# Attention and mixture of experts: expert work by single sequences instead of by pairs

## The chip, the cores and the metric

The kernel runs on all 8 cores of one Trainium2 chip, each core on 4 of the 32 sequences, with no exchange between cores. The metric is the device time of one execution in microseconds, that of the slowest core.

## The reference

Every token has 128 features; a sequence has 256 tokens. The input is normalised and goes through two branches, whose results are added to it:

```python
xn = _layernorm(x, axis=-1)
x = x + _L0_attn_ref(xn, ...) + _L0_ffn_ref(xn, ...)

# _L0_attn_ref: 16 heads of size 8, causal softmax attention, output product
# _L0_ffn_ref: latent attention (16 heads, 64 = 32 nope + 32 rope), then the experts
x = x + _attention(_rmsnorm(x, w_ln1), Wq, Wkva, Wkvb, Wo)
xn = _rmsnorm(x, w_ln2)
x_out = _moe(xn, ...)
return x + x_out

def _experts(x_flat, Wg, Wu, Wd):
    g = silu(einsum('nc,eci->nei', x_flat, Wg))
    u = einsum('nc,eci->nei', x_flat, Wu)
    return einsum('nei,eic->nec', g * u, Wd)

def _moe(...):      # 8 experts of width 64, two of them chosen, and one shared expert
    shared = mean(_experts(xf, sWg, sWu, sWd), axis=1)
    probs = softmax(xf @ Wgate + expert_bias)
    # the two largest, normalised to sum 1, are the weights comb; the rest is 0
    routed = einsum('ne,nec->nc', comb, _experts(xf, Wg, Wu, Wd))
    return shared + routed
```

All 8 experts are computed for every token, and the weights of those not chosen are zero.

## The kernel before, in words

**Blocks and slots.** The order of each engine is written out by hand. A loop over c = -1 .. NB (NB = 4 sequences of the core) has 12 slots k in each block c; `now` is 12 c + k, and half a slot more in the second half of a slot. In block c TensorE forms the scores of sequence c for the exponentials (`exp_pair`, 6 units for each of the two branches), the scores of sequence c + 1 for the maxima (`max_pair`, read by VectorE in L970), the products with the values (`pv_half`), their transposes (`norm`), and the projections of sequence c + 2 (`prep_*`). ScalarE does the exponentials (L1401) and evicts `pv_half` (`evict`, L1412). In block c + 1, slots 1 to 3, follow `norm(1, c, 1)`, `tail_in` (transposes), `tail_out` (output products), and on VectorE `tail` (L1005), whose first addition writes yy, the input of the experts, in L1014, and the second zz, what the result is added to. GpSimd adds twice more to zz in its own `tail` (L1622) at slot 5. Block 3 has no maxima and no projections left; block 4 = NB has only what is left of sequence 3.

**The experts, before.** They work on pairs: p = 0 for sequences 0 and 1, p = LAST = 1 for 2 and 3. A tile holds 512 tokens. For each pair:
- ScalarE sums the squares (`moe_sq`, L1427), VectorE scales the sum (`moe_ms`), GpSimd raises it to the power -1/2 (`moe_rms`, L1635), VectorE multiplies (`moe_x`, L1028), TensorE transposes (`moe_x`, L577), ScalarE evicts to x2 (L1441), VectorE forms the rest x2lo (L1034), and ScalarE copies for the gate (L1443).
- `moe_gate`: four small products. VectorE picks the two experts in 21 small operations (`moe_route1` to `moe_route5`, L1042 to L1093). `moe_c` transposes their weights, `moe_sel` spreads them over the rows of two experts by a product, ScalarE evicts that (L1461).
- `moe_g(p, f)` and `moe_u(p, f)`: f = 0..3 stands for two experts each (128 rows), f = 4 for the shared one. Each is three products 512 wide (high and low parts), then a tanh (`moe_th`, L1473), two products on VectorE (`moe_hg` L1101, `moe_hu` L1114), and the product with the weights (`moe_h`, L346), mostly on GpSimd.
- Down: of pair 0 feature-major, `moe_d(p, fs)`: five products 512 wide into one bank, ScalarE evicts, `moe_t` transposes, `moe_out` adds. Of the last pair token-major, `moe_y(fs)`: hT is the stationary operand, 20 products 128 wide, no transposes; `moe_end` adds in two halves.

Pair 0 goes through x, gate, g0, u0, g1, u1 in block 2, slots 7 to 11, through the rest but the down products in block 3, and has these in block 4, slots 0 to 3, among the last of the attention. Pair 1 goes through everything behind the loop (from L828 on for TensorE).

**Banks and waits.** `claim` (L216) gives a task one of the psum banks: the three of MISC, or from `now >= 12 * (NB + 1)` on all eight. `arrived` waits for a bank's result, `released` for its reader. Every engine works strictly in its written order; a wait holds all that is behind it. In block NB GpSimd does, at slot 5, `moe_rms(LAST)` and then `tail`:

```python
if k == 5 and before:
    if c == NB:
        moe_rms(LAST)
    tail(c - 1)
```

Of the kernel before, what the change touches and what calls it, by code (L numbers as in the profile page):

```python
# [18 lines left out]
S = 256  # L19
# [37 lines left out]
def build(nc, I, out, NB):  # L57
    with ExitStack() as ctx:
# [70 lines left out]
        x2T = aT[:, 0:512]  # L129
# [4 lines left out]
        hT = sb("hT", [128, 5, 512])  # L134
# [6 lines left out]
        rs = sb("rs", [128, 12, 4])  # L141
        ct2 = sb("ct2", [128, 512], F32R)
        chi = sb("chi", [128, 4, 8], F32R)
        bv, dT = th[0], th[1]
# [41 lines left out]
        s_bv, s_qz, s_end = sem("s_bv"), sem("s_qz"), sem("s_end")  # L186
# [5 lines left out]
        folds = hT[:].rearrange("p f t -> p (f t)")[:, 0:1152]  # L192
# [11 lines left out]
        TH = (0, 1, 3, 4, 2)  # L204
# [9 lines left out]
        LAST = NB // 2 - 1  # L214

        def claim(w, now, hold, *task):  # L216

            free = ends if now >= 12 * (NB + 1) else ends[:3]
            i = free.index(min(free))
            assert ends[i][0] <= now, task  # L220
            ends[i] = now + hold, len(use)
            use[task] = i, turns[i]
            if turns[i]:
                w.wait_ge(s_free[i], turns[i])
            elif i >= 3:
                w.wait_ge(*ATTENTION[i - 3])
            turns[i] += 1
            return BANKS[i], s_full[i]
# [106 lines left out]
        def moe_th_tile(p, f):  # L335

            return PT[f - 2][:, 0] if p == LAST and 2 <= f < 4 else th[f % 2][:]

        def moe_c_tile(p, f):
            return PT[f - 2][:, 1] if p == LAST and f >= 2 else cbs[f % 2][:]  # L340

        def moe_h(e, w, p, f, done=None):

            released(w, "u", f, p)
            released(w, "sel", f, p)
            e.tensor_tensor(hT[:, f, :], moe_th_tile(p, f), moe_c_tile(p, f), ALU.mult).then_inc(done or s_h, 1)  # L346
# [24 lines left out]
        def _(e):  # L371
# [198 lines left out]
            xx = [x2[:], x2lo[:]]  # L570

            def moe_x(p):

                bk, f = claim(w, now, 0, "mx", p)
                w.wait_ge(s_x2, p + 1)
                for i in range(4):
# [3 lines left out]
            def moe_gate(p):  # L580

                bk, f = claim(w, now, 0 if p == LAST else 0.5, "gate", p)
                released(w, "mx", p)
                w.wait_ge(s_wp, REST)
                for i in range(4):
# [3 lines left out]
            def moe_c(p):  # L589

                bk, f = claim(w, now, 0, "ct", p)
                w.wait_ge(s_cm, p + 1)
                cc = rt[:, 9:11].rearrange("p a i x -> p (a i x)").rearrange("p (i x) -> p i x", i=4)
                for i in range(4):
                    t = e.transpose(bk[0:16, 128 * i:128 * i + 128], cc[:, i, :], ident)
                t.then_inc(f, 1)

            def moe_sel(p, f):

                bk, s = claim(w, now, 0, "sel", f, p)  # L600
                released(w, "ct", p)
                w.wait_ge(s_wp, REST)
                mm(bk[:], selr[:, f, :], ct2[:], True, True).then_inc(s, 1)

            def moe_g(p, f):

                bk, s = claim(w, now, 0, "g", f, p)
                w.wait_ge(s_wb, WGU)
                w.wait_ge(s_xl, p + 1)
                mm3(bk[:], [wgs[:, u, 128 * f:128 * f + 128] for u in range(2)], xx, True, True).then_inc(s, 1)  # L610

            def moe_u(p, f):

                bk, s = claim(w, now, 0, "u", f, p)
                mm3(bk[:], [wus[:, u, 128 * f:128 * f + 128] for u in range(2)], xx, True, True).then_inc(s, 1)

            def moe_d(p, fs):

                if fs[0] == 4:
                    wd[0] = claim(w, now, 3, "wd", p)  # L620
                    w.wait_ge(s_wp, REST)
                    released(w, "g", 4, p)
                bk, s = wd[0]
                for f in fs:
                    M = 128 if f < 4 else 64
                    if f < 4:
                        w.wait_ge(s_h, 4 * p + f + 1)
                    t = mm(bk[:], wds[0:M, f, :], hT[0:M, f, :], f == 4, f == 3)
                if fs[-1] == 3:
                    t.then_inc(s, 1)  # L630

            wd = [None]

            def moe_t(p):

                bk, f = claim(w, now, 0, "mt", p)
                released(w, "wd", p)
                for i in range(4):
                    t = e.transpose(bk[:, 128 * i:128 * i + 128], dT[:, 128 * i:128 * i + 128], ident)
                t.then_inc(f, 1)  # L640

            def moe_y(fs):

                if fs[0] == 4:
                    y[:] = claim(w, now, 1, "y")
                    w.wait_ge(s_wp, REST)
                bk, done = y
                for f in fs:
                    M = 128 if f < 4 else 64
                    if f == 2:  # L650
                        w.wait_ge(s_h, 4 * LAST + 1)
                    elif f < 4:
                        w.wait_ge(s_h3, (1, 2, None, 3)[f])
                    else:
                        released(w, "g", 4, LAST)
                    for i in range(4):
# [1206 lines left out]
```

## Time and profile before

| | us |
|---|---|
| median of 3 runs | 222.71 |
| lowest and highest | 220.46, 225.16 |
| time of the profiled execution | 220.62 |
| its span, slowest core (7) | 218.8 |
| spans of the eight cores | 216.9 to 218.8 |
| mean granted TensorE clock of the eight cores | 0.929 to 0.945 |

The profile is of one execution on its slowest core. The span runs from the first to the last instruction; the time has 1.8 us more around it. PE is TensorE, DVE is VectorE, ACT is ScalarE, POOL is GpSimd. A granted clock of 1.00 is 2.4 GHz, of 0.50 is 1.2 GHz. A matmul's duration in the timeline includes its way through the pipeline, so that neighbours overlap; the chain counts each from where the one before it left off. A 32-bit product shows as two records for each instruction.

### The profile page before, as it was taken

The page shows a single profiled execution, that of the slowest core. Times are in us where ns is not written, and L with a number is a line of the kernel's source. Part 1 is how long each engine was busy: PE and PEld are TensorE (multiplying, and loading weights), DVE is VectorE, ACT ScalarE, POOL GpSimd, SP SyncE. Part 2 cuts the span into 40 slices and gives each one's busy share as a digit, 9 for nine tenths or more (in the row PEclk, how much of TensorE's full clock was granted, in tenths as well). Part 3 has the DMA queues.
Part 4 walks back from the last instruction along what each step waited for, and adds up shares of the span by engine and source line. Part 5 has one row for each costly group of instructions (what it writes and reads, how often), then busy time and mean ns, then how long its engine had stood idle before and what let it go on. Part 6 is the DMA issues. An engine that isn't in the chain of part 4 may idle for free.

```text
span 218.8 us, 5193 instructions; the slowest of 8 cores (216.9 to 218.8 us)
## 1 busy us (share of the span) xinstructions
PE 181.2 (83%) x2168; PEld 134.1 (61%) x2168; DVE 147.1 (67%) x310; ACT 94.8 (43%) x150; POOL 75.7 (35%) x91
## 2 busy tenths in 40 slices
PE   0558395966499999899999897999999999929993
PEld 0447374734387765688766676667676665517783
DVE  6699889697478876877775676676943222146982
ACT  2221225013355255557354547445496763232440
POOL 8479409289053386036054202100002413050020
PEclk9999859699679999999999999999999999995699
DMA  5962983200812300920320750000000000001001
GB/s 118 293 200 62 235 201 85 60 2 3 249 49 59 89 7 19 232 48 20 85 47 3 185 112 3 4 2 3 0 9 0 3 0 4 0 0 51 0 1 48
DMA packets 18440, 14.19 MB, mean 65 GB/s; under 512 B 6112, under 2 KB 14752, under 8 KB 18416
## 3 DMA queue, kind: packets, MB, share of 16 engines
q1 hardware_dynamic: 16560, 10.44, 18.8%
q10 hardware_dynamic: 1728, 3.15, 6.0%
q8 instruction: 17, 0.28, 0.6%
q0 software_dynamic: 128, 0.26, 0.4%
q14 instruction: 7, 0.06, 0.1%
HBM read 3.68 MB, written 0.52 MB: 19 GB/s over the span
## 4 chain that ended last, share of the span: by engine, by line
PE 57%; DVE 19%; issue 7%; ACT 6%; POOL 6%; ACTq 2%; DMA 2%; POOLq 1%; DVEq 0%
PE ps L376 16%; PE psm L376 14%; PE pse L376 13%; PE psv L376 8%; DVE R L970 6%; ACT PT L1401 3%; PE ps L473 3%; ACTq L326 2%; DMA xs<-in_x 2%; POOL tc_ L262 1%; POOL pB L267 1%; DVE tc_ L941 1%; ACT OT L1412 1%; POOL xn L1618 1%; DVE tc_ L262 1%
## 5 line engine op out<-in xcount | busy, mean ns | idle before, releaser
L970 DVE TRANSPOSE_TENSOR_REDUCE R<-psm 128x32 f32<-128x1024 f32 x42 | 52.3, 1246 | 24.9 <-PE psm L376 24.8
L1401 ACT ACTIVATE PT<-pse 128x1024 f32<-128x1024 f32 x42 | 43.1, 1025 | 28.6 <-PE pse L376 25.8
L376 PE MATMUL psm<-qsB,ks 63*128 63x512 f32 (+1 forms) x144 | 22.8, 423 | 1.3 <-DVE R L970 1.3
L376 PE MATMUL pse<-qsB,ks 64*128 64x512 f32 (+1 forms) x144 | 23.3, 428 | 0.0
L376 PE MATMUL pse<-identb,maskb 64*128 64x256 bf16 x128 | 13.2, 286 | 7.1 <-ACT PT L1401 5.1
L1412 ACT ACTIVATE OT<-psv 128x512 f32<-128x512 f32 x16 | 9.6, 600 | 15.8 <-PE psv L376 15.8
L1628 POOL TENSOR_TENSOR zz<-zz,yy 128x256 f32<-128x256 f32 x4 | 2.9, 728 | 37.4 <-DVE zz L1015 37.4
L376 PE MATMUL ps<-xs,wqx 128*128 128x256 f32 x72 | 12.6, 322 | 2.6 <-DVE wqx L1138 2.6
L376 PEld LDWEIGHTS psm<-qsB,ks 63*128 63x128 f32 (+1 forms) x144 | 12.2, 186 | 3.9 <-DVE R L970 1.7
L376 PE MATMUL psm<-identb,maskb 64*128 64x256 bf16 x128 | 13.2, 286 | 1.5 <-DVE R L970 1.4
L376 PEld LDWEIGHTS pse<-qsB,ks 64*128 64x128 f32 (+1 forms) x144 | 11.8, 188 | 2.8 <-issue 1.1
L376 PEld LDWEIGHTS ps<-xs,wqx 128*128 128x128 f32 x72 | 10.6, 218 | 4.4 <-DVE xs L913 2.8
L376 PEld LDWEIGHTS pse<-identb,maskb 64*128 64x128 bf16 x128 | 3.7, 95 | 15.5 <-ACT PT L1401 9.1
L252 POOL TENSOR_TENSOR ts_<-ts_,pA 128x512 f32<-128x512 f32 x3 | 3.5, 1158 | 27.5 <-DVE pA L920 27.5
L997 DVE RECIPROCAL rden<-ps 128x16 f32<-128x16 f32 x16 | 3.8, 240 | 13.2 <-PE ps L473 13.0
L376 PE MATMUL psv<-PT,vB 128*17 128x128 f32 x384 | 12.0, 274 | 0.0
L376 PE MATMUL psv<-PT,vA 128*9 128x128 f32 x384 | 12.0, 273 | 0.0
L376 PEld LDWEIGHTS psv<-PT,vB 128*17 128x17 f32 x384 | 9.8, 97 | 2.6 <-issue 1.7
L1373 ACT ACTIVATE pB<-tc_ 128x1024 fp32r<-128x1024 f32 x4 | 4.2, 1058 | 15.8 <-POOL tc_ L262 13.9
L473 PE MATMUL ps<-first,OT 128*128 128x128 f32 x64 | 10.0, 279 | 1.2 <-ACT OT L1412 1.2
L376 PEld LDWEIGHTS psv<-PT,vA 128*9 128x9 f32 x384 | 9.7, 91 | 1.3 <-issue 0.4
L376 PE MATMUL psm<-qsA,ksA 62*128 62x128 bf16 (+1 forms) x192 | 10.2, 227 | 0.3 <-DVE R L970 0.3
(256 smaller groups left out, 390.4 us busy)
## 6 DMA issues: line engine op xcount, KB each, us to landing
qsB<-pB ACTq DMA_DIRECT2D x12, 256.0 KB, 5.0
qsB<-pB SPq DMA_DIRECT2D x12, 256.0 KB, 4.6
qsA<-pA SPq DMA_DIRECT2D x22, 64.0 KB, 2.0
ksA<-pA SPq DMA_DIRECT2D x22, 64.0 KB, 2.0
tables<-in_tables SPq DMA_DIRECT2D x1, 640.0 KB, 9.6
hT<-in_folds SPq DMA_DIRECT2D x1, 576.0 KB, 8.4
xs<-in_x SPq DMA_DIRECT2D x2, 256.0 KB, 6.7
pB<-in_Wxk SPq DMA_DIRECT2D x1, 384.0 KB, 6.1
```

Source lines behind the costliest of these rows:

```text
L252: e.tensor_tensor(rA[:], fA[:], pA[:, 0], ALU.subtract).then_inc(s_ra, 1)
L262: e.tensor_tensor(tc_[:, :, a], tc_[:, :, a], ts_[:, :, a], ALU.add).then_inc(s_tr, 1)
L267: e.tensor_tensor(pB_lo[:, 2:6], rot, pB_hi[:, 2:6].bitcast(F32), ALU.subtract).then_inc(s_pb2, 1)
L326: e.dma_start(qsB[s][64 * i + k:64 * i + 64:ROWS_B].bitcast(F32), pB[:, k, i].bitcast(F32)).then_inc(done, 16)
L376: return e.matmul(o, l, r, start=start, stop=stop, skip_group_check=True)
L473: t = e.transpose(bk[:, c:c + 128], OT[n % 2][:, 256 * a + 128 * qt:256 * a + 128 * qt + 128], ident)
L970: e.tensor_reduce(red, max_bank(b, u)[:].rearrange("p i (c q) -> p (i c) q", q=32), AX.X, ALU.max, apply_transpose=True).then_inc(s_mr, 1)
L997: step(e.reciprocal(rd, v[:, :, :, d]))
L1373: e.activation(pB_hi[:, 2:6], rot, ACT.Copy).then_inc(s_pb1, 1)
L1401: e.activation(PT[g % 4], exp_bank(b, u)[:], ACT.Exp, scale=(8.0 ** -0.5, 0.125)[br]).then_inc(s_pt, 1)
L1412: e.activation(OT[n % 2][:], PV[:], ACT.Copy).then_inc(s_ot, 1)
L1628: step(e.tensor_tensor(z, z, y, ALU.add))
```

## The change

The experts work on one sequence s of 256 tokens at a time, LAST is NB - 1 = 3, and two column blocks f share one tile of 512: `moe_g(s, h)` and `moe_u(s, h)` with h = 0, 1 hold f = 2h and 2h + 1 in the halves of a bank, h = 2 is the shared expert. Each half is three products 256 wide, so a group is six. `moe_h` works on a tile of both. All down products are token-major in `moe_y(s, t)`, five for each half t of the sequence. `moe_d`, `moe_t`, ScalarE's `moe_d` and `moe_end` are gone. The small tiles (x2, ct2, hT) have a half for even and one for odd sequences. `claim` gives all banks from slot 2 of block NB on. Each sequence has its own store.

Order: sequence s has x, gate, g0, u0 in slots 7 to 10 of block s + 1, and the rest in block s + 2: weights and shared expert in slot 0, sel0 1, g1 2, u1 3, sel1 4, down in 7 and 8. Sequence 3 has everything behind the loop.

```diff
-        LAST = NB // 2 - 1
+        LAST = NB - 1
...
-            free = ends if now >= 12 * (NB + 1) else ends[:3]
+            free = ends if now >= 12 * NB + 2 else ends[:3]
...
+        def moe_h(e, w, s, h, done):
+
+            released(w, "u", h, s)
+            released(w, "sel", h, s)
+            if s >= 2:
+                arrived(w, "y", s - 2)
+            e.tensor_tensor(hT[:, s % 2, 2 * h:2 * h + 2, :], th[h][:].rearrange("p (f t) -> p f t", f=2), cbs[h][:].rearrange("p (f t) -> p f t", f=2),
+                            ALU.mult).then_inc(done, 1)
...
+            def moe_g(s, h):
+
+                bk, done = claim(w, now, 0, "g", h, s)
+                w.wait_ge(s_wb, WGU)
+                w.wait_ge(s_xl, s + 1)
+                for j in range(2 if h < 2 else 1):
+                    f = 2 * h + j
+                    t = mm3(bk[:, 256 * j:256 * j + 256], [wgs[:, u, 128 * f:128 * f + 128] for u in range(2)], [own_half(x, s) for x in (x2, x2lo)], j == 0, True)
+                t.then_inc(done, 1)
...
+            def moe_y(s, t):
+
+                if t == 0:
+                    y[:] = claim(w, now, 1.5, "y", s)
+                    released(w, "g", 2, s)
+                    h = (s_h, s_h3)[s == LAST]
+                    w.wait_ge(h, 2 if s == LAST else 2 * s + 2)
+                bk, done = y
+                for f in (4, 0, 1, 2, 3):
                     M = 128 if f < 4 else 64
+                    m = mm(bk[:, 128 * t:128 * t + 128], hT[0:M, s % 2, f, 128 * t:128 * t + 128], wds[0:M, f, :], f == 4 and t == 0, f == 3)
+                if t == 1:
+                    m.then_inc(done, 1)
```

TensorE's order in the loop (s1: 1 <= c < NB, s2: 2 <= c <= NB) and behind it:

```diff
+                    if k == 9:
+                        if s1:
+                            moe_g(c - 1, 0)
...
+                    if k == 0 and s2:
+                        moe_c(c - 2)
+                        moe_g(c - 2, 2)
...
+                        if s2:
+                            moe_sel(c - 2, 0)
                     if k == 2:
+                        if c == NB:
+                            moe_g(c - 2, 1)
                         if before:
                             tail_in(c - 1)
...
+                        if s2 and body:
+                            moe_g(c - 2, 1)
                     if k == 3:
+                        if c == NB:
+                            moe_u(c - 2, 1)
+                            moe_sel(c - 2, 1)
                         if before:
                             tail_out(c - 1)
...
                     if k == 7:
+                        if s1:
+                            moe_x(c - 1)
...
+                        if s2:
+                            moe_y(c - 2, 0)
                     if k == 8:
+                        if s1:
+                            moe_gate(c - 1)
+                        if s2:
+                            moe_y(c - 2, 1)
...
                     if k == 10:
...
+                        if s1:
+                            moe_u(c - 1, 0)
             now = 12 * (NB + 1)
             moe_x(LAST)
+            moe_gate(LAST)
             moe_g(LAST, 0)
-            moe_gate(LAST)
             moe_u(LAST, 0)
+            moe_g(LAST, 2)
             moe_g(LAST, 1)
             moe_u(LAST, 1)
...
             moe_c(LAST)
...
+            moe_y(LAST, 0)
+            moe_y(LAST, 1)
```

VectorE (the last block and behind the loop), ScalarE and GpSimd:

```diff
                     if k == 3:
+                        if c == NB:
+                            moe_hg(c - 2, 1)
+                            moe_hu(c - 2, 1)
                         if before:
                             tail(c - 1)
...
+                    if k == 11 and s1:
+                        moe_route5(c - 1)
             moe_ms(LAST)
             moe_x(LAST)
+            if NB > 1:
+                moe_out(LAST - 1)
             moe_xlo(LAST)
+            moe_route1(LAST)
             moe_hg(LAST, 0)
             moe_route2(LAST)
+            moe_route3(LAST)
             moe_hu(LAST, 0)
             moe_route4(LAST)
             moe_route5(LAST)
+            moe_hg(LAST, 2)
+            moe_hg(LAST, 1)
             moe_hu(LAST, 1)
             moe_h(e, w, LAST, 0, s_h3)
             moe_h(e, w, LAST, 1, s_h3)
+            moe_out(LAST)
```

```diff
                     if k == 2:
                         if before:
                             tail(c - 1)
...
+                        if s2:
+                            moe_sel(c - 2, 0)
+                    if k == 3 and s2:
+                        moe_th(c - 2, 1)
```

```diff
                     if k == 3:
...
+                        if s2:
+                            moe_h(e, w, c - 2, 0, s_h)
...
                     if k == 6:
+                        if s1:
+                            moe_rms(c - 1)
+                        if s2:
+                            moe_h(e, w, c - 2, 1, s_h)
```

## Rows read from the trace of the kernel before

**Rows 1.** The page of the slowest core: busy time, share, instructions

```profile
PE 181.2 (83%) x2168; PEld 134.1 (61%) x2168; DVE 147.1 (67%) x310; ACT 94.8 (43%) x150; POOL 75.7 (35%) x91
```

**Rows 2.** Busy of PE, PEld, DVE, ACT, POOL by stretch; granted clock, DMA

```profile
122.00:152.00 30.00, 27.70 (x448) 20.38 (x444) 20.80 (x44) 15.65 (x26) 2.63 (x4) 1.00 0.25 54
152.00:190.00 38.00, 37.27 (x471) 24.52 (x467) 14.55 (x36) 23.80 (x36) 6.59 (x6) 1.00 0.01 3
190.00:219.00 29.00, 20.77 (x104) 16.96 (x103) 17.04 (x41) 8.11 (x18) 4.07 (x4) 0.82 0.07 19
```

**Rows 3.** Waits of TensorE, 122 to 152 us: total, times, longest

```profile
PE pse L376 <- ACT PT L1401: 1.1, 3, 0.7
```

**Rows 4.** The chain that ended last: start us, us, what

```profile
102.35 0.91 PE ps L376 x6
...
144.86 1.82 PE ps L376 x11
...
148.66 0.89 PE ps L376 x3
...
168.21 0.42 PE ps L376
...
200.58 2.76 PE pse L376 x6
...
207.25 1.40 PE psm L376 x6
...
213.45 2.06 PE ps L376 x16
```

**Rows 5.** Timeline of TensorE: start us, us, instructions

```profile
187.24 1.02 PE L376 MATMUL ps<-hT,wds 128*128 128x512 f32 x2
```

**Rows 6.** Timeline of VectorE at the end of block 2

```profile
155.93 1.25 DVE L970 TRANSPOSE_TENSOR_REDUCE R<-psm 128x32 f32<-128x1024 f32 x1 [0.30 <-PE psm L376]
...
157.28 0.18 DVE L1090 CAST chi<-rt 128x32 fp32r<-128x32 f32 x1
...
157.59 0.18 DVE L1093 TENSOR_TENSOR rt<-rt,chi 128x32 f32<-128x32 f32 x1
157.69 0.68 DVE L1101 SCALAR_TENSOR_TENSOR th<-th,ps 128x512 f32<-128x512 f32 x1
```

**Rows 7.** Timeline of all engines, 182 us to the end

```profile
182.60 1.02 ACT L1401 ACTIVATE PT<-psm 128x1024 f32<-128x1024 f32 x1 [1.53 <-PE psm L376]
...
186.80 0.60 PE L473 MATMUL ps<-first,OT 128*128 128x128 f32 x4
...
191.54 0.42 DVE L1014 TENSOR_TENSOR yy<-ps,xn 128x256 f32<-128x256 f32 x1 [3.38 <-PE ps L376]
...
192.97 1.02 POOL L1635 TENSOR_TENSOR rs<-rs,half 128x4 f32<-128x4 f32 x1 [7.44 <-DVE rs L1020]
...
194.02 1.21 DVE L1028 TENSOR_TENSOR th<-yy,rs 128x512 f32<-128x512 f32 x1 [1.13 <-POOL rs L1635]
194.76 1.05 POOL L1630 TENSOR_TENSOR zz<-zz,crow 128x256 f32<-128x256 f32 x1
...
198.87 1.71 PE L376 MATMUL psm<-gw,aT 128*128 128x8 f32 x8
199.11 0.60 ACT L1473 ACTIVATE th<-psm 128x512 f32<-128x512 f32 x1 [1.11 <-PE psm L376]
...
215.54 0.76 DVE L1127 TENSOR_TENSOR zz<-ps,zz 128x256 f32<-128x256 f32 x2 [1.59 <-PE ps L376]
```

**Rows 8.** Timelines of VectorE and GpSimd in blocks 2 and 3

```profile
139.68 0.65 DVE L1028 TENSOR_TENSOR th<-yy,rs 128x512 f32<-128x512 f32 x1
...
169.91 1.28 POOL L346 TENSOR_TENSOR hT<-th,cbs 128x512 f32<-128x512 f32 x1 [2.53 <-ACT cbs L1461]
```

**Rows 9.** Busy time and granted clock by stretch in the tail

```profile
196.00:198.00 2.00, 0.57 (x1) 0.50 (x2) 1.29 (x2) 1.17 (x2) 0.00 (x0) 0.50 0.00 0
...
206.00:208.00 2.00, 2.00 (x11) 1.49 (x11) 1.97 (x4) 1.59 (x3) 0.00 (x0) 0.94 0.00 0
```

More of the change, by code:

```diff
@@ L568, in tail_out, with moe_x, moe_gate @@
                 t.then_inc(f, 1)
[L570 to L576, printed above, removed]
+            def moe_x(s):
+                bk, f = claim(w, now, 0, "mx", s)
+                w.wait_ge(s_x2, s + 1)
+                for i in range(2):
                     t = e.transpose(bk[:, 128 * i:128 * i + 128], th[0][:, 128 * i:128 * i + 128], ident)
                 t.then_inc(f, 1)
-            def moe_gate(p):
-                bk, f = claim(w, now, 0 if p == LAST else 0.5, "gate", p)
-                released(w, "mx", p)
+            def moe_gate(s):
+                bk, f = claim(w, now, 0 if s == LAST else 0.5, "gate", s)
+                released(w, "mx", s)
@@ L584, in moe_gate @@
                 w.wait_ge(s_wp, REST)
-                for i in range(4):
+                for i in range(2):
                     t = mm(bk[:, 8 * i:8 * i + 8], x2T[:, 128 * i:128 * i + 128], gw[:], i == 0, True)
                 t.then_inc(f, 1)
[L589 to L595, printed above, removed]
-                t.then_inc(f, 1)
@@ L612, in moe_u @@
[L612 to L624, printed above, removed]
-                    M = 128 if f < 4 else 64
[L626 to L656, printed above, removed]
-                        c = slice(128 * i, 128 * i + 128)
-                        t = mm(bk[:, c], hT[0:M, f, c], wds[0:M, f, :], f == 4 and i == 0, f == 3)
-                    if f == 3:
-                        t.then_inc(done, 1)
+            def moe_c(s):
+                bk, f = claim(w, now, 0, "ct", s)
+                w.wait_ge(s_cm, s + 1)
+                for i in range(2):
+                    t = e.transpose(bk[0:16, 128 * i:128 * i + 128], CC[:, i, :], ident)
+                t.then_inc(f, 1)
@@ L1705, in _ @@
                         gp_rlo(e, w, n2)
-            moe_h(e, w, LAST, 2)
         @block.sync
@@ L1754, in _ @@
             for c in range(-1, NB + 1):
[L1755 to L1756 removed]
+                n1, n2 = c + 1, c + 2
+                even, soon = c % 2 == 0, c + 2 < NB
                 for k in range(12):
[L1758 to L1759 removed]
                     if k == 6 and soon and c >=  -1:
```

474 lines of the change are left out of this document (181 added, 293 removed).

## Prediction

> **What bounds the kernel now.** I read the page first [rows 1]: TensorE is busy for 83% of the span and VectorE for 67%. An average over the span hides the stages, so the table by stretches comes next [rows 2]. The reader is to see that from 122 us to 190 us TensorE stands still for only 30.00 - 27.70 = 2.3 us and 38.00 - 37.27 = 0.7 us: there the kernel is as long as TensorE's list of work. From 190 us on it is busy for 20.77 of 29 us and its granted clock is 0.82. The table of waits [rows 3] says who ends most of the small gaps of 122 to 152 us: ScalarE's softmax exponentials. In the tail, from the last addition yy at 191.54 us on, a chain through VectorE, GpSimd, ScalarE and TensorE decides [rows 7], and more than a third of that tail runs at the half clock, 1.2 GHz of 2.4 [rows 9]. So two questions decide this change: what it adds to TensorE's list ahead of the last exponential (E, ending at 183.6 us [rows 7]), and how long the chain from yy (T, 191.54 us) to the end becomes.
>
> **TensorE's list.** I price each task at the full clock from the chain and the timeline [rows 4, 5, 7]. A group of three products 512 wide costs 0.89 us, gate and one such group 1.82 us, four transposes 0.60 us (186.80 us in rows 7), a selection 0.42 us, one down product 512 wide 1.02 us, eight token-major down products 128 wide 2.06 us, so 0.26 us each. A group of six products 256 wide, which the changed code uses, stands in the trace already for the projections: 0.91 us, so 0.15 us each. The same arithmetic therefore costs nearly the same in either form, and I count the narrowing at 0 to 0.1 us a group.
> Where the traces set 0.15 us for a 256-wide product, the Trainium skill's page "TensorE: Matmul & The Clock Gate", section "Back-to-back issue gap", has the spacing of warm matmuls follow their width, about 0.11 us at 256; by it alone a group of six would cost 0.65 us. Rows 4 do not agree with that for these operands.
>
> One sequence in the new form costs: transposes of x 0.3, gate 0.44 (half of 1.82 - 0.93), four groups 4 x 0.91 = 3.64, shared group (three narrow) 0.5, transposes of the weights 0.3, two selections 0.84, ten down products 2.6. That is 8.6 us. Before, the pair of sequences had, ahead of E, x 0.6, gate and g0 1.82, seven groups 6.2 less 0.3 where they follow each other directly, shared group included 0.9, weights 0.6, four selections 1.7: 11.5 us. After, ahead of E stand sequences 0 and 1 whole and the first half of sequence 2 (x, gate, g0, u0 = 0.3 + 0.44 + 0.91 + 0.91 = 2.56): 2 x 8.6 + 2.6 = 19.8 us. Added: 8.3 us. It is the down projections of two sequences, which stood behind E, and the first half of a third sequence, which stood in the tail.
>
> What hides it: of the idle 3.0 us in rows 2, the gaps behind an exponential or an eviction in block 2 (about 1.2 us) and one behind an eviction in block 3 (0.5 us) lie where a new task now stands. I take -1.7; bounds 0 and -3.0.
> What it stalls: moe_c of sequence 1 now sits right behind the first exponential's scores of block 3, and waits for moe_route5, which VectorE does behind the last maximum of block 2. In rows 6 that maximum takes 1.25 us and the routing behind it ends 1.85 us after the maximum began, while TensorE has only some 0.6 us of scores to do. That wait, in order, holds all of TensorE: 1.2 us. The added routing on VectorE in block 1 (21 small operations of 0.18 us, some 0.2 us each with the step between them [rows 6], two 512-wide products of 0.69 us [rows 6]) fits into a stretch where VectorE has room, but for the last two units: 0.3 us. Sum +1.5; bounds 0 and +4 (VectorE behind by a unit in blocks 1 and 2 each).
> E moves by 8.3 - 1.7 + 1.5 = **+8.1 us**.
>
> **From E to T.** Before, two 512-wide down products stood ahead of the last pv_half, which could have begun 0.8 us earlier (1.02 each, started 1.2 us before the exponential's end), and one more (1.02) ahead of the norm, where ScalarE's eviction alone (0.6) would have held it: 0.8 and 0.3 us come back. Against that, VectorE now does moe_hg and moe_hu of sequence 2 ahead of yy, and they wait for a tanh that ScalarE does behind an eviction and a selection. From the start of norm (186.80 [rows 7]): norm 0.6, selection 0.35, group 0.91, six transposes 0.9, then ScalarE 0.6 (second eviction) + 0.6 (selection) + 0.6 (tanh [rows 7]), VectorE 2 x 0.69 = 1.4 [rows 6]: T is 5.96 us behind it instead of 191.54 - 186.80 = 4.74. Net 1.2 - 0.8 - 0.3 = **+0.1 us**; bounds -1.1 and +2. The freed psum banks (all eight from this point on) cost nothing, as their last users are done.
>
> **From T to the end.** Before, 218.8 - 191.54 = 27.3 us. After, only 256 tokens are left, which shortens each step; but one thing is put in the way. At c = NB TensorE has moe_y of sequence 2 ahead of moe_x(LAST), and moe_y waits for both halves of moe_h(2). The second of these is on GpSimd behind moe_rms(LAST) and the two additions of tail. Queued behind TensorE's wait: everything of sequence 3. Step by step, from T: pow ends at 2.45 and the second addition at 4.27, as before [rows 7]; moe_h 1.28 [rows 8] to 5.6; moe_y(2), ten products. TensorE has then stood still for 6 us, and in rows 7 and 9 a shorter such stretch with two small groups in it left it at half clock at 196 to 206 us, where six wide products take 2.76 us, against 1.40 us at 207 us [rows 4]. So 2.6 us at the full clock, 5.1 us at the ratio of these rows; I take 4.4, as the low end needs a clock that this stillness does not touch: to 10.1. Transposes 0.4, then ScalarE, VectorE's x2lo and ScalarE's copy at 0.4 each (256 wide, like yy in rows 7), and with hand-over the gate 0.85 (half of 1.71 [rows 7]): to 12.6. Then VectorE is the chain, in its order: route1 1.3; it waits for g0 (1.5 at half clock) and its tanh to 14.9; hg 0.7, route2 and 3 1.5, hu 0.7, route4 and 5 1.5, the shared half 0.85, hg and hu 1.4, both moe_h 1.3: to 22.9. Ten down products 2.6, last addition 0.4 (0.42 us for 256 wide [rows 7]), store about 2.3: 28.3. Net **+1.0 us**. Without the wait for moe_y(2) the transposes could begin at 3.1 and not at 10.1; that is the 7 us on which the halved tail is lost.
> Two of the old costs go: moe_x took 1.21 us in the tail beside GpSimd and 0.65 us in block 2 [rows 7, 8], and the product on VectorE beside GpSimd's moe_h goes the same way. The Trainium skill's "GPSIMD Engine Reference", section "1. Specifications", says that GpSimd shares its SBUF interfaces with VectorE when that has two SBUF inputs; these rows agree. The last moe_h are both on VectorE now, with GpSimd at rest.
>
> **Sum.** 8.1 + 0.1 + 1.0 = +9.2 us on the profiled execution's 220.6 us (span 218.8 and 1.8 around it): 229.8 us. Its time is 2.1 us under the median of the three runs shown (222.7), which reach from 220.5 to 225.2; I round up and say 230.0. The likeliest case's own range is 226 to 235.
>
> **Rivals.**
> - The halved tail wins (not slower). Place: GpSimd's moe_h(2) and moe_y(2) at the head of the tail. If TensorE finds the product ready, moe_x(LAST) follows at T + 3.1 (pow, then moe_x 0.65), the gate ends at T + 5.0, and VectorE's chain of 10.3 us, 2.6, 0.4 and 2.3 us follow: 20.6 us instead of 27.3. With +8.2 before T that is 220.6 + 1.5 = 222.1. It decides where moe_y(2) is done by T + 7.5 instead of 10.1 (227.2 us), and wholly where moe_h(2) ends by T + 0.5. For it: the work itself is halved. Against: GpSimd's program order, with pow and two additions that end 4.27 us after T in rows 7.
> - TensorE has more room than it seems: its busy time is modelled, and the added work vanishes in part. At the bound of rows 2 and no new stall, E moves by 5.3 and the clock is back at once in the tail (y(2) at 2.6, gate and g0 short by 1.1: -2.9): 220.6 + 5.3 + 0.1 - 1.9 = 224.1. For it: waits on ScalarE in rows 3. Against: the chain runs through TensorE almost without issue time.
> - Narrow products at half the price of wide ones (the spacing by width): 81 of them ahead of the end's chain at 0.15 - 0.116 us (half of 0.23) = -2.8: 227.0. Against: all groups of six in rows 4's stretch cost 0.8 to 0.9 us.
> - VectorE becomes the bound in blocks 1 and 2: 20.80 us of 30 are taken in block 2 [rows 2], and routing now comes in every block. The stall bound of +4 and as much again where GpSimd's pow (1.02 us) delays rope: 220.6 + 9.2 + 4 = 234.
> - It doesn't do what it says: the last experts stay 512 wide. Excluded by the diff.
>
> **Chances.** Forecast (226 to 235 without a named rival) 0.55; VectorE bound 0.12; more room 0.13; halved tail 0.15; narrow products 0.05. I leave 0.1 on either side: 222.5 to 235.5. A change under 2% (4.45 us) can't be told from none for this kernel. Faster by more, under 218.3: 0.06, where the halved tail and the room in the body come together (222.1 less 2.8 and some more). Within: 0.22, the rest of the halved tail, most of more room, half of the narrow products. Slower, over 227.2: 0.72.
>
> **What would show it.** Right: the last exponential ends near 192 us; TensorE's idle in the middle no larger than 3 us; a gap of about 6 us on TensorE between tail_out and moe_y(2), ended by GpSimd's moe_h; moe_y(2) at granted clock 0.5; the last addition some 26 us after the last yy. Wrong: an exponential's end before 188 us (the added work was hidden), moe_x(LAST) within 4 us of yy (the rival), or waits of TensorE on VectorE over 4 us in blocks 1 and 2.

## The result and the profile after

The change makes the kernel slower: 261.18 us, the median of 6 runs (255.61 to 264.02), against 221.16 us for the kernel before (median of 6). The ratio is 1.165, with a 95% interval from 1.158 to 1.173, or some +37 us. This ratio, like those below, leaves out the executions in a slower state (the cores of one die over 1% longer at a lower clock, or a time over 1.5% above the fastest), which here are four of the six, the profiled one among them. The forecast was 230.0 us, at most 235.5. The sign was right and the size was not: +9 us were foreseen, about four times as much came. The profiled execution took 255.61 us with a span of 253.6 us; it is the fastest of the six, so what follows explains its own +35 us (253.6 against 218.8).

The page of the slowest core, its busy line, the granted clock in 40 slices of 6.34 us and TensorE's busy tenths over them, to be held against [rows 1]:

```profile
PE 195.4 (77%) x2256; PEld 150.9 (60%) x2256; DVE 155.7 (61%) x360; ACT 95.6 (38%) x159; POOL 77.2 (30%) x94
...
PE   0664868649999889979868698799569878817955
...
PEclk9999589797999999997995779979999999965575
```

TensorE's busy time grew by 14 us and the span by 35, so TensorE now stands still where it did not. The table by stretches shows it (columns as in [rows 2], the kernel after):

```profile
122.00:152.00 30.00, 22.90 (x288) 17.54 (x288) 13.70 (x29) 10.86 (x20) 4.23 (x6) 0.77 0.26 55
152.00:190.00 38.00, 30.55 (x384) 22.30 (x379) 18.89 (x52) 15.41 (x23) 3.22 (x3) 0.96 0.03 6
190.00:219.00 29.00, 24.80 (x358) 19.45 (x356) 11.97 (x40) 14.94 (x26) 3.40 (x4) 1.00 0.02 6
219.00:253.60 34.60, 22.03 (x101) 19.14 (x99) 12.36 (x38) 6.96 (x18) 4.64 (x5) 0.63 0.03 8
```

From 122 to 190 us it was busy for 64.97 of 68 us before [rows 2] and is busy for 53.45 now. VectorE and ScalarE are busy for less of that stretch than before too, so none of the three is the bound. The engines wait for each other, and the table of waits names for what. TensorE, 105 to 215 us, the kernel after (us in total, times, longest):

```profile
PE ps L377 <- ACT aT L1380: 5.1, 3, 2.3
PE ps L377 <- DVE hT L1064: 4.7, 2, 2.5
PE ps L377 <- ACT cbs L1397: 2.7, 2, 1.6
PE ps L377 <- DVE th L1059: 2.5, 1, 2.5
PE ps L593 <- DVE rt L1052: 2.0, 2, 1.2
PE pse L377 <- ACT PT L1340: 1.2, 4, 0.7
```

The first five, 17.0 us together, have no counterpart in the kernel before, where all of TensorE's waits from 105 to 184 us came to 3.3 us. Only the fifth stood in the forecast. The second, third and fourth are of a kind that the forecast did not look at: TensorE does not wait for an operand, but for a psum bank. One of them in the timeline of 130 to 133 us:

```profile
131.57 0.41 DVE L1062 SCALAR_TENSOR_TENSOR hT<-hT,ps 64x256 f32<-64x256 f32 x1
...
132.01 0.42 DVE L1064 TENSOR_TENSOR hT<-hT,ps 64x256 f32<-64x256 f32 x1
...
132.49 0.80 PE L377 MATMUL ps<-ct,selr 128*128 128x256 f32 x2 [2.49 <-DVE hT L1064]
```

The selection (`selr`) reads nothing of `hT`. It writes the bank in which the shared expert's gate and up products lie until VectorE's second product at 132.01 us has read them. During the attention only three banks are open to such tasks, `claim` hands them out in turn, and some of the experts' tasks had come to lie three claims apart. Followed through the code, g2, sel0, g1 and u1 of sequence 0 all get one bank, in slots 0, 1, 2 and 3 of block 2, and g2, sel0, g1 and sel1 of sequence 1 all get one, in slots 0, 1, 2 and 4 of block 3: each a slot or two behind the one before, whose result is still being read. In the kernel before, one bank also went from the shared group to sel0, g2, sel2 and sel3, but over slots 3 to 11 of block 3, and its trace has no such wait.

What the chip does with that differs by core. The cores of the same execution (span, mean granted clock):

```profile
core 0: 252.4 us, clock 0.888
core 1: 248.4 us, clock 0.900
...
core 6: 253.6 us, clock 0.882
```

Cores 1 and 6 have the same waits of 2.5, 2.5 and 1.2 us between 125 and 150 us. The windows of that stretch (busy times as above, then the granted clock):

```profile
125.00:150.00 25.00, 17.65 (x302) 13.88 (x306) 13.28 (x28) 11.47 (x21) 4.07 (x5) 1.00 0.27 59
...
125.00:150.00 25.00, 18.27 (x231) 14.27 (x226) 9.62 (x20) 7.87 (x17) 2.91 (x4) 0.73 0.30 64
```

The upper is core 1, the lower core 6: on core 6 the clock was at half from 132 to 141 us, from the end of the first of these waits on, and it did 231 instead of 302 products in the same time. Core 1 has its fall later: granted clock 0.77 from 175 to 190 us, where core 6 has 1.00. Worked out from the granted clock of such windows (0.91, 0.73 and 0.93 in the 70 us from 105 to 175 us; 0.77 in 15 us), core 6 spent some 20 us of its blocks at half clock and core 1 some 7. Core 0, on the same die as core 1 and with the same waits, spent some 17 us there (0.86, 0.93 and 0.77 from 125 to 190 us), and its span is 4.0 us longer than core 1's; so this is no matter of one die, and another execution, of 258.37 us, has spans from 248.1 to 256.6 us over both. On core 6 the chain of work has the group u1 of six products 256 wide at 1.65 us (granted clock 0.50 from 146 to 148 us); at full clock the gate's four small products and such a group together take less:

```profile
113.16 1.42 PE ps L377 x10
...
146.08 1.65 PE ps L377 x6
```

The last exponential ends at 214.2 us on core 6 and at 208.7 to 209.5 us on cores 1 to 3, which fell for the shorter time; E was 181.8 to 183.6 us before. So E moved by some 26.5 us on cores 1 to 3 and by 31 us on the slowest.

The tail, T at 222.26 us, timeline of the kernel after, to be held against [rows 7]:

```profile
222.26 0.42 DVE L967 TENSOR_TENSOR yy<-ps,xn 128x256 f32<-128x256 f32 x1
...
224.41 0.93 DVE L982 TENSOR_TENSOR th<-yy,rs 128x256 f32<-128x256 f32 x1 [0.80 <-POOL rs L1554]
225.14 0.78 POOL L1549 TENSOR_TENSOR zz<-zz,crow 128x256 f32<-128x256 f32 x1
225.88 1.26 POOL L346 TENSOR_TENSOR hT<-th,cbs 128x512 f32<-128x512 f32 x1
...
227.19 5.52 PE L377 MATMUL ps<-wds,hT 64*128 64x128 f32 x20 [5.62 <-POOL hT L346]
...
232.51 0.63 PE L576 MATMUL ps<-first,th 128*128 128x128 f32 x2
...
234.65 0.99 PE L377 MATMUL psv<-gw,aT 128*128 128x8 f32 x4 [1.51 <-ACT aT L1380]
...
245.33 5.49 PE L377 MATMUL psm<-wds,hT 64*128 64x128 f32 x20 [1.94 <-DVE hT L346]
...
250.86 0.42 DVE L1077 TENSOR_TENSOR zz<-psm,zz 128x256 f32<-128x256 f32 x1 [5.68 <-PE psm L377]
```

Here the forecast's picture is on the chip, step by step: a gap of 5.62 us that GpSimd's moe_h ends, moe_y(2) at half clock (5.5 us for the ten products of both halves, of which each shows as two records), the transposes at T + 10.25, the last addition at T + 28.6 where some 26 were forecast. The tail is 31.3 us long instead of the 28.3 forecast, mainly since moe_y(3) ran at half clock as well.

### The profile page after: what moved, and what is told of

Same layout as the page of the kernel before. It is cut to its first block, busy times and chain, and to the rows that moved or that the text cites. A ratio compares the mean times of both kernels' runs of the same rounds, so it can differ in the third digit from the quotient of the medians.

```text
span 253.6 us, 5453 instructions; the slowest of 8 cores (248.1 to 253.6 us)
## 1 busy us (share of the span) xinstructions
PE 195.4 (77%) x2256; PEld 150.9 (60%) x2256; DVE 155.7 (61%) x360; ACT 95.6 (38%) x159; POOL 77.2 (30%) x94
## 4 chain that ended last, share of the span: by engine, by line
PE 57%; DVE 21%; ACT 10%; issue 6%; POOL 2%; ACTq 1%; DMA 1%; POOLq 0%; DVEq 0%
PE ps L377 17%; PE psm L377 13%; PE pse L377 12%; PE psv L377 9%; DVE R L923 6%; ACT PT L1340 4%; PE ps L474 2%; ACTq L327 1%; DMA xs<-in_x 1%; ACT OT L1351 1%; DVE tc_ L894 1%; DVE th L1059 1%; DVE x2lo L988 1%; ACT aT L1380 1%; PE ps L576 1%
## 5 line engine op out<-in xcount | busy, mean ns | idle before, releaser
L346 POOL TENSOR_TENSOR hT<-th,cbs 128x512 f32<-128x512 f32 x6 | 7.6, 1274 | 67.6 <-ACT cbs L1397 44.7
L377 PE MATMUL psm<-qsB,ks 63*128 63x512 f32 (+1 forms) x144 | 23.9, 439 | 1.3 <-DVE R L923 1.3
L377 PE MATMUL pse<-qsB,ks 64*128 64x512 f32 (+1 forms) x144 | 24.8, 452 | 0.0
L377 PE MATMUL pse<-identb,maskb 64*128 64x256 bf16 x128 | 13.9, 299 | 6.3 <-ACT PT L1340 3.8
L377 PE MATMUL ps<-wds,hT 128*128 128x128 f32 (+1 forms) x60 | 11.9, 348 | 5.6 <-POOL hT L346 5.6
L377 PEld LDWEIGHTS psm<-qsB,ks 63*128 63x128 f32 (+1 forms) x144 | 13.0, 198 | 4.0 <-DVE R L923 1.7
L377 PE MATMUL psm<-identb,maskb 64*128 64x256 bf16 x128 | 13.8, 298 | 1.3 <-DVE R L923 1.1
L377 PEld LDWEIGHTS pse<-qsB,ks 64*128 64x128 f32 (+1 forms) x144 | 12.6, 199 | 2.9 <-issue 0.8
L377 PEld LDWEIGHTS ps<-wds,hT 128*128 128x128 f32 (+1 forms) x60 | 9.6, 234 | 7.3 <-POOL hT L346 5.8
L377 PE MATMUL psv<-PT,vA 128*9 128x128 f32 x384 | 12.7, 284 | 0.2 <-ACT PT L1340 0.2
```

The lines of the kernel that those rows point to most:

```text
L346: e.tensor_tensor(hT[:, s % 2, 2 * h:2 * h + 2, :], th[h][:].rearrange("p (f t) -> p f t", f=2), cbs[h][:].rearrange("p (f t) -> p f t", f=2),
L377: return e.matmul(o, l, r, start=start, stop=stop, skip_group_check=True)
```

## The experiments

The theory: TensorE's list is as long as forecast, and what E moved beyond those 8 us (26 to 31 in all) comes from the order in which the change put the tasks, through psum banks and one late eviction. A rival: the new forms cost more than they seem to, the 256-wide groups or the token-major down products. A second rival: VectorE's and ScalarE's added work. The first four kernels change the kernel after in one thing each, e1 to e3 only in order and e4 by added work. "After" in an expectation is the changed kernel. E and T are read on all eight cores.

**e1, the order of the tail.** The first half of sequence 3 stands ahead of moe_y(2):

```diff
@@ TensorE, c = NB
-                        if s2:
+                        if s2 and body:
                             moe_y(c - 2, 0)
@@ TensorE, the end
             moe_u(LAST, 0)
+            moe_y(LAST - 1, 0)
+            moe_y(LAST - 1, 1)
@@ VectorE, the end
-            if NB > 1:
-                moe_out(LAST - 1)
...
             moe_route5(LAST)
+            moe_out(LAST - 1)
```

> In the last block TensorE leaves moe_y of sequence 2 out of the loop and does moe_x, gate, g0 and u0 of sequence 3 first, then moe_y of sequence 2; VectorE adds its result behind route5. Theory A (TensorE's written order is what holds the tail: it stood 5.6 us for GpSimd's moe_h): moe_x follows within 3.5 us of the last yy, the way from yy to the end falls from 31.3 to 25 us or less, and the time by about 6 us. Rival (the tail is held by VectorE's own list, and the freed time returns as waits for it): under 2 us gained.

Measured: 254.41 us, ratio 1.148 (1.140 to 1.155), so about 4 us gained where 6 were expected. On the slowest core (7) T is at 222.87 us and the tail 26.7 us long: 4.6 us less than after, and not the 25 us or less of the expectation; moe_y(2) still runs at the half clock, only elsewhere. Its TensorE timeline:

```profile
226.00 0.69 PE L576 MATMUL ps<-first,th 128*128 128x128 f32 x2 [3.82 <-DVE th L984]
...
231.88 5.52 PE L377 MATMUL psm<-wds,hT 64*128 64x128 f32 x20
```

The transposes come at T + 3.1, as the rival "halved tail" of the prediction had them. The tail then falls just below that of before (27.3).

**e2, ScalarE's two moves of moe_x one slot earlier.** The change had moved them behind slot 7's exponential:

```diff
-                    if k == 8 and s1:
+                    if k == 7 and s1:
                         moe_x(c - 1)
```

> ScalarE evicts x of a sequence in slot 7 as before the change, not in slot 8 behind another exponential. Theory A (TensorE's waits ahead of the gate in blocks 1 to 3, 1.4 + 1.4 + 2.3 us, come from this slot): they go, the last exponential ends about 4 to 5 us earlier, and the time falls by as much or more where the clock gains too. Rival (they are the length of the chain transposes, eviction, x2lo, copy, whatever the slot): under 1.5 us gained.

Measured: 251.70 us, ratio 1.130 (1.119 to 1.142). The last exponentials end at 204.6 to 208.3 us on the eight cores (after: 208.7 to 214.2). Its waits of TensorE show which one went, and that the others stayed:

```profile
PE ps L377 <- DVE hT L1064: 4.7, 2, 2.5
PE ps L377 <- ACT cbs L1397: 2.5, 2, 1.3
PE ps L377 <- DVE th L1059: 2.5, 1, 2.5
...
PE ps L377 <- ACT aT L1380: 0.7, 2, 0.4
```

The wait for the gate's operand fell from 5.1 to 0.7 us and the end of the exponentials by some 4 to 6 us. This wait is one on an operand, and one slot of a written order made it.

**e3, the shared expert's group at the end of the block before.** Thus its bank is free long before the selection asks for it:

```diff
@@ TensorE
                     if k == 0 and s2:
                         moe_c(c - 2)
-                        moe_g(c - 2, 2)
+                    if k == 11 and s1:
+                        moe_g(c - 1, 2)
@@ VectorE: moe_hg(c - 2, 2) from slot 1 to slot 0
@@ ScalarE: moe_th(c - 2, 2) from slot 1 to slot 0
```

> The shared expert's group moves from slot 0 of the next block to slot 11, its tanh and its two products on VectorE to slot 0. Theory A (moe_sel of the first half waits 2.5 and 2.2 us only because it takes the psum bank of the shared group; it reads nothing of it): both waits go or fall under 0.5 us, the last exponential ends 4 us earlier or more. Rival (TensorE is then held by the next wait of the same chain of VectorE): the sum of TensorE's waits on VectorE in blocks 2 and 3 stays, under 1.5 us gained.

Measured: 247.82 us, ratio 1.115 (1.108 to 1.122); the last exponentials at 202.4 to 206.3 us. The row "DVE hT" of 4.7 us is gone from the waits, and "ACT aT" is as before it:

```profile
PE ps L377 <- ACT aT L1381: 5.1, 3, 2.3
PE ps L377 <- DVE th L1060: 2.5, 1, 2.5
PE ps L377 <- ACT cbs L1398: 2.5, 2, 1.3
```

E fell by 6 to 8 us where the wait measured 4.7 us. The rest fits the clock, which nobody tested apart: on core 4, the slowest, it is now 0.91, 0.93 and 0.93 in the stretches from 105 to 175 us, and on core 5, the fastest, 1.00, where cores 5 and 6 of the kernel after had 0.91, 0.73 and 0.93.

**e4, products that nobody reads, in TensorE's idle time of the tail.** 20, 5 and 8 products 512 wide into free banks, on top of the reference's work:

```diff
+            def fill(n, task):
+                bk, f = claim(w, now, 0, "fill", task)
+                for i in range(n):
+                    t = mm(bk[:], wus[:, 0, 0:128], wgs[:, 0, 0:512], True, True)
...
@@ behind tail_out at c = NB: fill(20, 0); behind moe_x(LAST): fill(5, 1); behind moe_sel(LAST, 1): fill(8, 2)
```

> Only the tail: 20 products of weights by weights, whose result is not read, between tail_out and moe_y of sequence 2, 5 ahead of the last gate, 8 ahead of the last moe_y. Theory A (the half clock costs here what its rows say): moe_y of sequences 2 and 3 fall from 5.3 and 5.5 us to about 2.6 each, the gate from 0.85 to 0.45, and the time from the last yy to the end by 5.5 to 7 us. Rival (the chain over VectorE hides it, or the filling itself delays): under 2 us gained.

Measured: 254.74 us (252.96 to 261.05), three runs that give no ratio. The tail is 27.7 to 27.9 us on all cores, 3.5 less than after, between the 5.5 to 7 of the theory and the 2 of its rival. moe_y(2) now runs at the full clock:

```profile
224.21 4.82 PE L377 MATMUL ps<-wgs,wus 128*128 128x512 f32 x20
230.19 3.05 PE L377 MATMUL ps<-wds,hT 64*128 64x128 f32 x20 [1.16 <-POOL hT L346]
...
240.90 0.58 PE L593 MATMUL psv<-first,rt 128*16 128x128 f32 x2 [2.13 <-DVE rt L1065]
```

So the half clock costs this tail 2.5 us in moe_y(2) (5.52 against 3.05). But the gain stops where TensorE begins to wait for VectorE's routing (2.13 us): behind the gate VectorE's own list is the chain, and TensorE's speed counts only ahead of it and behind it.

**e5, the three orders together** (e1, e2 and e3).

> The edits of e1, e2 and e3 together, no filling. Theory A (the order written out by hand and the psum banks cost the time): they add up, about -4.5 for each of e1 and e2 and -7 for e3 from the changed kernel: 241 to 245 us, with TensorE's waits on moe_hg of the half 1 and on the eviction of sel0 left. Rival (waits only move): above 246 us.

Measured: 237.35 us, ratio 1.069 (1.059 to 1.079), E at 195.8 to 200.4 us. That is below the 241 to 245 expected, and the waits did not only move. Against the ratio of 1.165, the three alone had taken off 0.018, 0.035 and 0.051, which makes 0.103, and together they take off 0.096: within their intervals they add up. On core 0 what remains of the bank chain is two kinds of hand-over:

```profile
PE ps L377 <- DVE th L1062: 2.5, 1, 2.5
PE ps L377 <- ACT cbs L1399: 2.5, 2, 1.3
```

**e6, these two as well.** ScalarE evicts the first selection ahead of the tail's work; u1 and the second selection come one slot later on TensorE, with their readers:

```diff
@@ TensorE: moe_u(c - 2, 1) from slot 3 to 4, moe_sel(c - 2, 1) from slot 4 to 5
@@ VectorE: moe_hu(c - 2, 1) from slot 4 to 5
@@ ScalarE: moe_sel(c - 2, 1) one slot later, and
                     if k == 2:
+                        if s2:
+                            moe_sel(c - 2, 0)
                         if before:
                             tail(c - 1)
...
-                        if s2:
-                            moe_sel(c - 2, 0)
```

> As e5; besides, ScalarE evicts sel0 ahead of tail's evictions in slot 2, TensorE does u1 in slot 4 and sel1 in slot 5 instead of 3 and 4, VectorE moe_hu in slot 5 and ScalarE sel1 in slot 6. Theory A: the waits on the eviction of sel0 (1.2 and 1.3 us) and on moe_hg (2.5 us) go, and the last exponential ends 4 to 6 us earlier than in e5. Rival (yy comes later by ScalarE's 0.6 us in every block, and the next in-order wait takes over): under 1.5 us gained on e5.

Measured: 230.79 us, ratio 1.034 (1.020 to 1.049). E is at 191.7 to 193.4 us on all cores. The waits of TensorE, slowest core, 105 to 192 us:

```profile
PE ps L593 <- DVE rt L1055: 0.9, 1, 0.9
PE ps L377 <- ACT cbs L1399: 0.8, 2, 0.5
PE ps L377 <- ACT aT L1382: 0.7, 2, 0.4
PE ps L377 <- DVE th L1062: 0.5, 1, 0.5
```

With 2.9 us of these waits left, E stands where the forecast had it (near 192), and the granted clock is 1.00 from 105 to 190 us on all eight cores. From a ratio of 1.165 to 1.034, the same work in another order is worth some 29 us. The second rival, VectorE's and ScalarE's added work, is out with it: all of that work is still there.

**e7 and e10, the new forms alone, in the kernel before.** e7 makes the down projections of pair 0 token-major; e10 makes each experts' group of three 512-wide products six 256-wide ones:

```diff
@@ e7
-                    t = mm(bk[:], wds[0:M, f, :], hT[0:M, f, :], f == 4, f == 3)
+                    for i in range(4):
+                        q = slice(128 * i, 128 * i + 128)
+                        t = mm(bk[:, q], hT[0:M, f, q], wds[0:M, f, :], f == 4 and i == 0, f == 3)
@@ e10
-                mm3(bk[:], [wgs[:, u, ...] for u in range(2)], xx, True, True).then_inc(s, 1)
+                for i in range(2):
+                    t = mm3(bk[:, 256 * i:256 * i + 256], [wgs[:, u, ...] for u in range(2)], [x[:, 256 * i:256 * i + 256] for x in (x2, x2lo)], i == 0, True)
+                t.then_inc(s, 1)
```

> The kernel before with one part of the change: the down products of pair 0 token-major (20 narrow ones instead of five wide ones, an eviction and four transposes). By the rows of the trace 20 x 0.26 = 5.2 us of TensorE against 5 x 0.95 + 0.6 = 5.4: no change that can be measured, within 1 us of the kernel before. Rival (token-major down products are a cost of the change of their own): slower by 2 us or more.

> The kernel before with one part of the change: each group of three products 512 wide of the experts becomes six products 256 wide into the same bank. By the rows a group costs 0.91 instead of 0.89 us, and where groups follow each other directly 0.91 instead of 0.70: 0 to 1.5 us slower in all. Rival (narrow products are a cost of the change of their own, 0.15 us each instead of half of 0.23, 108 of them: 3.7 us, and more at the half clock): slower by 3 us or more.

Measured: e7 222.38 us, ratio 1.001 (0.996 to 1.005); e10 221.74 us, ratio 1.000 (0.994 to 1.005). To within some 1 us neither form costs anything. This rival is out. The same group g0 in both timelines of TensorE at full clock, first in the kernel before (three products) and then in e10 (six, core 0), each with the next task's first row:

```profile
152.96 0.48 PE L376 MATMUL ps<-x,wgs 128*128 128x512 f32 x1
153.27 0.40 PE L376 MATMUL ps<-x2lo,wgs 128*128 128x512 f32 x1
...
153.83 0.39 PE L376 MATMUL pse<-identb,maskb 64*128 64x256 bf16 x4
```

```profile
151.30 0.36 PE L376 MATMUL ps<-x,wgs 128*128 128x256 f32 x1
...
151.62 0.40 PE L376 MATMUL ps<-x,wgs 128*128 128x256 f32 x2
151.86 0.28 PE L376 MATMUL ps<-x2lo,wgs 128*128 128x256 f32 x1
...
152.19 0.39 PE L376 MATMUL pse<-identb,maskb 64*128 64x256 bf16 x4
```

Inside a group the wide products start 0.24 us apart (153.27, then 153.51 us) and the narrow ones 0.12 us (two from 151.62 to 151.86 us); at both ends stands a hand-over of 0.2 to 0.3 us, and the group takes TensorE 0.87 us in the one form and 0.89 in the other.

**e8 and e9, unread products in the tail of the kernel before and of e6.** e8 adds 7, 5 and 6 such products to the kernel before, and opens all eight banks from slot 3 of block NB on instead of from its end; e9 adds 12, 5 and 6 to e6:

```diff
@@ e8
-            free = ends if now >= 12 * (NB + 1) else ends[:3]
+            free = ends if now >= 12 * NB + 3 else ends[:3]
...
+                        if c == NB:
+                            fill(7, 0)
@@ e9
+                        if c == NB:
+                            fill(12, 0)
```

> The kernel before with 7 + 5 + 6 products whose result is not read, behind the last tail_out, behind moe_t and ahead of the last g0; all psum banks are free from slot 3 of the last block. If the half clock of the tail costs what its rows say (17 wide products at 0.46 instead of 0.23 us and a gate at 1.7 instead of 0.9), the way from the last yy to the end falls by 3 to 5 us. Rival (VectorE's list is the bound of the tail as soon as TensorE is faster): under 1.5 us.

> e6 with products whose result is not read: 12 behind the last tail_out, 5 ahead of the last gate, 6 ahead of the last moe_y. In e4 these won 3.5 us of the tail, of which moe_y of sequence 2 was a part that is hidden now. Theory A: the way from the last yy to the end falls from 23.4 to 25.9 us in e6 to 20 to 22, and the time to 222 to 225 us. Rival (VectorE's list is the bound, as in e8): under 1 us gained on e6.

Measured: e8 220.82 us, ratio 0.997 (0.993 to 1.001), against a gain of 3 to 5 us expected: a miss. Its TensorE waits, from 190 us on, say why:

```profile
PE ps L595 <- DVE rt L1107: 2.3, 1, 2.3
```

TensorE was faster and then waited 2.3 us for VectorE's routing: most of the old tail is bound by VectorE's list. On the two cores with a granted clock of 1.00 from 193 to 218 us (0 and 6) the tail is 25.8 us, 1.5 less than the 27.3 of before; on the six with 0.92 or 0.93 there it is 27.3 us still. e9 took 224.84 us, ratio 1.014 (1.007 to 1.021), and its tail 21.3 us (core 3: T 199.19, span 220.5), against 23.4 to 26.5 in e6. Both down projections run at full clock, core 3:

```profile
206.38 3.08 PE L377 MATMUL pse<-wds,hT 64*128 64x128 f32 x20
...
214.60 3.05 PE L377 MATMUL ps<-wds,hT 64*128 64x128 f32 x20 [0.57 <-DVE hT L346]
```

In the halved form the clock gained 2.1 us of tail or more on every core. That VectorE's shorter list is the reason fits these rows and is not tested apart.

**e11, moe_y(1) out of the body.** e9 with the down projection of sequence 1 behind the last tail_out, in place of ten of the unread products:

```diff
                         if c == NB:
-                            fill(12, 0)
+                            moe_y(LAST - 2, 0)
+                            moe_y(LAST - 2, 1)
+                            fill(2, 0)
...
-                        if s2 and body:
+                        if c == 2:
                             moe_y(c - 2, 0)
```

> e9 with the down products of sequence 1 moved from slots 7 and 8 of block 3 to the place behind the last tail_out, where TensorE stands still, in the place of 10 of the 12 filling products; its addition and its store follow. Theory A (up to the last exponential the kernel is as long as TensorE's list, and 2.6 us of that list fit into the gap of the tail): the last exponential ends 2 to 2.6 us earlier than in e9 (191.4 to 193.1 us on seven cores), the tail stays at 21 to 22 us, the time is 221 to 223 us. Rival (the addition on VectorE ahead of x2lo, and the smaller gap, give it back): under 0.7 us gained on e9.

Measured: 223.06 us (11 runs), ratio 1.004 (1.001 to 1.007); E at 188.7 to 190.7, some 2.6 us earlier than on most cores of e9; T at 196.0 to 198.0, tail 21.1 to 21.3 us. The time is at the upper end of the 221 to 223 expected. The best version of the new tiling thus reaches the kernel before and does not pass it: its tail is 6 us shorter, its T 6 us later.

## Why the prediction was wrong, by its own steps

**TensorE's list, +8.3 us ahead of E: held, with one price read wrongly.** e10 and e7 put the two forms at a ratio of 1.000 and 1.001. Gate and one group of six measured 1.42 us at full clock in the changed kernel (0.44 + 0.91 forecast). e11 took one sequence's down products, 2.6 us in the forecast, out from ahead of E, and E came some 2.6 us earlier. But a 256-wide product does not cost 0.15 us, as the forecast made it by dividing 0.91 by six: the products start 0.12 us apart, and the rest of the 0.91 is hand-over, which a group of three wide ones has too. The price of a group holds, that of a product does not. The Trainium skill's "TensorE: Matmul & The Clock Gate", section "Back-to-back issue gap", has the spacing follow the width; the rows of e10 and of the kernel before agree with it (0.12 and 0.24 us), and where the prediction reads rows 4 as against it, it is the reading that is wrong.

**What hides it, -1.7 us: too much, within its bounds.** Of the 3.3 us of waits of before, 2.2 us on core 6 and 3.0 us on core 1 remain as rows that are not of the new kind, so 1.1 and 0.3 us were filled.

**What it stalls, +1.5 us with bounds 0 and +4: this step failed.** 17.0 us of new waits stand there (core 6; 16.7 on core 1). The one that was foreseen, moe_c behind the routing, came at the size foreseen, twice (1.2 and 0.8 us). Missed were:
- ScalarE's moe_x one slot later, 5.1 us in three blocks. e2 undid it: 0.7 us.
- The banks: 4.7 us behind the shared group, 2.7 behind a selection's eviction, 2.5 behind a tanh and its product. e3 undid the first, whose row went; e6 undid the other two together, and 0.8 and 0.5 us of them are left. The forecast asked after banks only behind E, where all eight are open and the answer was nothing; ahead of E, with three open, it did not ask.
- The clock. The 5 us between cores 1 and 6 are its price for 20 us at half against 7. It comes with the waits, since it went with them (1.00 from 105 to 190 us in e6), but why one core's clock fell at a wait that another's passed is open.

The bound of +4 was VectorE being late by a unit: it looked only at engines that might have too much to do. Here none had. The account of core 1: 8.3 of work, 16.7 of waits, less 0.3 filled, makes 24.7 of the 26.5 us measured. The remaining 2 us are near the 2.7 that 7 us at half clock would cost at the ratio of cores 6 and 1 (5 us for 13); no run tested that by itself. And e6, with 2.9 us of waits, has E at 191.7 to 193.4 us, against 181.8 to 183.6: about +9.8 where +8.1 was forecast.

**From E to T, +0.1: the sum held, partly by luck.** It is 8.1 us on all cores and 7.9 before. Both terms were about twice too large: the way from E to the norm fell by 0.4 us (2.7 against 3.2) and not by 1.1, and the way from the norm to T grew by 0.6 us (5.4 against 4.7) and not by 1.2.

**From T to the end, +1.0: right mechanism, size off.** It is +4.0 (31.3 against 27.3 us). The gap was forecast at 6 and was 5.62 us; moe_y(2) took 5.3 us up to the transposes where 4.4 were taken; the transposes came at T + 10.25 against 10.1. The missing 3 us are moe_y(3): priced at 2.6 us at full clock, it took 5.5 at half. I had rows for a half clock behind stillness and used them for the first half of the tail only, though there is stillness ahead of the second too (1.94 us just before moe_y(3)). With TensorE kept busy, e9 has both at 3.05 to 3.08 us, and e4 has moe_y(2) at 3.05.

**The rivals.** VectorE as the bound of blocks 1 and 2 (234 us) falls: VectorE is busy for 13.70 of 30 us, less than before. TensorE with more room than it seems (224 us) falls: E moved by 26.5 us and more, and 9.8 in e6, not by 5.3. Narrow products at half the price: they are at half the price of wide ones (0.12 against 0.24 us), so the rival had the mechanism; the 2.8 us that it hoped for did not come, as the group with its hand-overs takes 0.87 to 0.90 us in both forms and e10's ratio is 1.000. The halved tail wins: its order does, in e1, and e9's tail (21.3 us) is near its 20.6; in the code as changed it could not. The sign that would show me wrong, "waits of TensorE on VectorE over 4 us in blocks 1 and 2", did come up (9.2 us over all blocks), though not by VectorE's load, as I had argued it. The sign for the forecast's E, a last exponential near 192 us, failed.

## What to carry to other kernels

Where an order is written by hand and a few buffers go round in turn, one moved task shifts every later claim: write down for each claim who had the bank last and when its last reader is done, on both sides of the change, before any cost of the work itself. A stretch in which TensorE, VectorE and ScalarE are all less busy than before was the mark of such a chain here, and undoing it and one late eviction, with the order of the tail, was worth some 29 us against 8 of added work. And a clock that falls behind stillness is to be priced in every such place of a tail, but only as far as TensorE is the chain there: in e8 the full clock gained 1.5 us of the tail where 3 to 5 were expected.

## What the hardware showed unexpectedly

- The cores of one execution part under the same waits: with the same waits of 2.5 us, granted clock 1.00 on core 1 and 0.73 on core 6 from 125 to 150 us, then 0.77 on core 1 and 1.00 on core 6 from 175 to 190 us, and spans from 248.1 to 253.6 us. In the profiled execution of the kernel before, whose TensorE hardly waits there, all are within 216.9 to 218.8 us; further executions of it have single cores at up to 222.3 us.
- Unread products kept the clock at full speed in the tail (moe_y 3.05 us instead of 5.5, e4 and e9), and in e8 they cost the kernel before nothing that shows (ratio 0.997, 0.993 to 1.001).
- VectorE's 256-wide moe_x beside GpSimd's additions took 0.93 us, and 0.38 us at its fastest in the same execution. The Trainium skill's "GPSIMD Engine Reference", section "1. Specifications", says that the two share SBUF interfaces and contend when VectorE has two SBUF inputs; these rows agree.
